# V's weights loaded by ScalarE's DMA queue, and V units of two blocks taken in turn

### What does this kernel compute?

```python
# x: 8 x 2048 x 1024, f32; one sequence for each core
v = einsum('bsd,ed->bse', x, w_v) + b_v          # 2048 x 1024 by 1024 x 1024
q, k = x w_q^T + b_q, x w_k^T + b_k              # 129 wide
attn = softmax(q [k_0; k]^T)
y = layernorm(x + (x + attn [v_0; v]))
W_eff = W + up_aux (lora_up (lora_down down_aux))
out = layernorm(y + y W_eff^T + b)
```

### What was edited?

SP issues the x pieces alone; ScalarE issues weight pieces 0 to 3 ahead of its table load, and each of weight pieces 4 to 7 after the cast that frees its buffer. TensorE takes, for each contraction pair, units 4 to 7 and then units 8 to 11 (once four evacuations are done), and units 12 to 15 one by one after that. VectorE's and GpSimd's programs stay as they are.

```diff
--- before.py
+++ after.py
@@ -162,17 +162,10 @@
             def load_x(k, slot):
                 sy.dma_start(STG[slot][:, :], xP_d[k, :, :]).then_inc(q_xp[k], 16)
 
-            def load_wv(k, slot):
-                sy.dma_start(STG[slot][:, :], wvP_d[k, :, :]).then_inc(q_wv[k], 16)
-
             for p in range(4):
                 load_x(p, p)
-                load_wv(p, 4 + p)
             for p in range(4):
                 load_x(4 + p, 8 + p)
-            for p in range(4):
-                sy.wait_ge(a_xp, p + 1)
-                load_wv(4 + p, p)
             for h in range(2):
                 sy.dma_start(WQS[:, 4 * h * WQ:4 * (h + 1) * WQ],
                              wqkP_d[h, :, :]).then_inc(q_wqk[h], 16)
@@ -294,21 +287,12 @@
                 for p in range(4):
                     te.wait_ge(v_xp, p + 1)
                     vblocks(range(4, 8), p)
-                for p in range(4):
                     te.wait_ge(a_wv, p + 1)
                     if p == 0:
-                        for c in (0, 1):
-                            for u in range(8, 12):
-                                if c == 0:
-                                    te.wait_ge(v_v, u - 7)
-                                vmm(u, c)
-                        for c in (0, 1):
-                            for u in range(12, 16):
-                                if c == 0:
-                                    te.wait_ge(v_v, u - 7)
-                                vmm(u, c)
-                    else:
-                        vblocks(range(8, 16), p)
+                        te.wait_ge(v_v, 4)
+                    vblocks(range(8, 12), p)
+                for u in range(12, 16):
+                    vunit(u)
 
             def vunit(u):
                 te.wait_ge(v_v, VPREV[u] + 1)
@@ -632,6 +616,12 @@
         @blk.scalar
         def _(ac):
 
+            def load_wv(k, slot):
+                ac.dma_start(STG[slot][:, :], wvP_d[k, :, :]).then_inc(q_wv[k], 16)
+
+
+            for p in range(4):
+                load_wv(p, 4 + p)
             ac.preload_act_table_set("natural_log_exp_and_others")
 
             def cast_wqk(h):
@@ -715,6 +705,8 @@
 
             for p in range(4):
                 cast_x(p, p)
+                ac.wait_ge(a_xp, p + 1)
+                load_wv(4 + p, p)
             for p in range(4):
                 cast_wv(4 + p)
             for h in range(2):
```

### What did one profiled run look like?

How to read it: one execution, slowest core, us unless ns; L and a number is a source line. 1 busy time by engine, 2 the same in 40 slices (tenths; PEclk the granted TensorE clock), 3 DMA queues, 4 the chain that set the end, 5 groups by cost and what they waited for, 6 DMA issues and landing times.

```text
span 287.6 us, 4371 instructions; the slowest of 8 cores (283.9 to 287.6 us)
## 1 busy us (share of the span) xinstructions
PE 274.2 (95%) x1316; PEld 118.4 (41%) x1316; DVE 183.9 (64%) x315; ACT 124.6 (43%) x203; POOL 167.6 (58%) x108
## 2 busy tenths in 40 slices
PE   7869999999999999999999999999999999999990
PEld 2324444443344443444444444444444444444450
DVE  0126319012867688797786877968778778654883
ACT  3211562132114423555644745547356564442463
POOL 0000000910499609999979779788697796978510
PEclk9997999999999999999999999999999999999997
DMA  6999999798299435265588387587687835531233
GB/s 166 298 316 339 318 346 329 95 141 130 22 296 344 77 73 111 59 90 146 155 136 206 90 187 192 100 219 128 141 215 77 214 109 109 148 103 34 44 150 147
DMA packets 63215, 47.45 MB, mean 165 GB/s; under 512 B 54070, under 2 KB 54074, under 8 KB 63192
## 3 DMA queue, kind: packets, MB, share of 16 engines
q1 hardware_dynamic: 57968, 40.27, 54.8%
q0 software_dynamic: 3008, 6.63, 10.7%
q10 hardware_dynamic: 2216, 0.28, 0.7%
HBM read 28.61 MB, written 8.40 MB: 129 GB/s over the span
## 4 chain that ended last, share of the span: by engine, by line
PE 85%; DMA 5%; DVE 4%; SPq 1%; DVEq 1%; issue 1%; ACT 1%; ACTq 0%
PE PB L394 39%; PE PB L270 18%; PE PB L407 14%; DMA stg<-wvP 5%; PE PB L365 5%; PE PB L263 2%; PE PB L261 2%; PE PB L368 2%; DVE ST L551 1%; DVE ring L548 1%; PE PB L384 1%; SPq L163 1%; DVEq L570 1%; PE PB L323 1%; SPq L166 1%
## 5 line engine op out<-in xcount | busy, mean ns | idle before, releaser
L394 PE MATMUL PB<-VH,pt 128*128 128x512 bf16 x512 | 113.5, 379 | 0.0
L394 PEld LDWEIGHTS PB<-VH,pt 128*128 128x128 bf16 x512 | 48.8, 98 | 60.3 <-issue 3.6
L270 PE MATMUL PB<-WV,XT 128*128 128x512 bf16 x256 | 59.5, 387 | 4.1 <-DVE WV L481 4.1
L407 PE MATMUL PB<-WEFF,x1t 128*128 128x512 bf16 x248 | 55.6, 379 | 0.0
L673 ACT ACTIVATE p<-PB,NM 128x2048 bf16<-128x2048 f32 x16 | 31.5, 1967 | 29.0 <-DVE NM L506 28.8
L497 DVE CAST VH<-PB 128x512 bf16<-128x512 f32 x32 | 21.1, 687 | 35.4 <-PE PB L270 35.4
L793 POOL TENSOR_TENSOR ring<-ring,VT 128x1024 f32<-128x1024 f32 x16 | 37.6, 2352 | 3.6 <-POOL VT L789 3.6
L270 PEld LDWEIGHTS PB<-WV,XT 128*128 128x128 bf16 x256 | 24.5, 99 | 36.8 <-issue 10.3
L801 POOL TENSOR_TENSOR ring<-ring,BB 128x1024 f32<-128x1024 f32 x16 | 37.7, 2353 | 2.7 <-POOL ring L798 0.5
L781 POOL TENSOR_TENSOR ring<-ring,BVB 128x1024 f32<-128x1024 f32 x16 | 37.7, 2354 | 0.3 <-POOL BVB L808 0.3
L502 DVE TENSOR_REDUCE M<-PB 128x1 f32<-128x2048 f32 x16 | 36.6, 2290 | 1.0 <-PE PB L368 1.0
(11 more groups left out here) (71 smaller groups left out, 198.5 us busy)
## 6 DMA issues: line engine op xcount, KB each, us to landing
stg<-xP SPq DMA_DIRECT2D x16, 512.0 KB, 17.1
out<-ring SPq DMA_DIRECT2D x15, 512.0 KB, 2.9
stg<-wvP SPq DMA_DIRECT2D x8, 512.0 KB, 14.6
ring<-x POOLq DMA_DIRECT2D x8, 512.0 KB, 9.7
ring<-x SPq DMA_DIRECT2D x8, 512.0 KB, 4.6
WEFF<-WT POOLq DMA_DIRECT2D x8, 256.0 KB, 10.4
WQS<-wqkP SPq DMA_DIRECT2D x2, 576.0 KB, 16.5
V0B<-v0b SPq DMA_DIRECT2D x1, 512.0 KB, 18.7
```

The lines of the kernel that those rows point to most:

```text
L270: return te.matmul(bank(VBANK[u]), XT[:, c * S + t * 128:c * S + (t + 1) * 128], WV[:, c * D + n * 512:c * D + (n + 1) * 512], start=(c == ...
L394: ins = te.matmul(bank(4 + n), PT[i % 4][:, c * 128:(c + 1) * 128], VH[:, c * D + n * 512:c * D + (n + 1) * 512], start=(c == 0), stop=(c ...
L407: ins = te.matmul(bank(6 + n), X1T[i % 4][:, c * 128:(c + 1) * 128], WEFF[:, c * D + n * 512:c * D + (n + 1) * 512], start=(c == 0), stop= ...
```

### How fast was the old version?

| what | value |
|---|---|
| time, median of 3 runs | 289.25 us (288.73 to 293.25) |
| the profiled execution's own time | 289.62 us |
| its span, slowest core | 287.6 us |
| TensorE matmul (PE) busy | 274.2 us, 95% |
| VectorE (DVE) busy | 183.9 us, 64% |
| ScalarE (ACT) busy | 124.6 us, 43% |
| GpSimd (POOL) busy | 167.6 us, 58% |
| x pieces (16 on SP's queue), issue to landing | 17.1 us median |
| weight pieces (8 on SP's queue), issue to landing | 14.6 us median |

### Faster or slower?

Run time went up by 2.8%.

The changed kernel took 297.77 us (median of 4 runs, 296.93 to 298.06), the kernel before beside it 289.58 us: a ratio of 1.0282 with a 95% interval of 1.0246 to 1.0318. The profiled execution took 297.75 us, its span on the slowest core 295.9 us, where before had 287.6. Busy times hardly moved (TensorE 274.7 us, VectorE 184.0, ScalarE 124.6, GpSimd 167.5): of the 8.3 us more of span, 7.8 are idle time of TensorE. One new wait of 8.2 us is the main part.

The account below looks back on a forecast made before the run. The start was taken to bound the kernel, where TensorE waits for the first x and weight pieces. V ending at 53.5 us against 45.28 adds 8.2 us to 289.25, giving 297.5 us, between 292.5 and 299.5.

Parts of the forecast that it names:

- the forecast 53.5: End of V on TensorE: 32.7 us plus 19.0 us for 88 matmuls and 1.8 us of clock, 8.2 us later.
- the start sets the end, and a shift of it reaches the end whole: TensorE from 45.28 us on: nearly always busy, so the 8.2 us shift of V's end reaches the kernel's end whole.
- the fourth weight piece lands about when it did: Weight transfers at the start: neither fewer nor smaller, so the fourth piece should land about when it did.
- the two queues share evenly and x piece 7 lands with the last weight piece, at 31.3 us: Transfers at the start: x piece 7, before twelfth of sixteen pieces, lands with the last weight piece, taken as 31.3 us.
- the late x piece and the new order make the wait together: TensorE in V: 24 matmuls no longer precede the fourth evacuation, which follows x piece 7's cast; x piece 7 lands at 31.3 us.
- cast and evacuation behind the late piece end at 32.7 us: VectorE after x piece 7 lands: its cast and the fourth evacuation add 1.4 us, to 32.7 us.
- the clock after the wait costs 1.8 us: TensorE's 88 matmuls behind the wait: low clock adds 1.8 us to 19.0 us, as after the wait before the change.
- the sum can start from the slowest core of before: End of V: 53.5 us set against 45.28 us before, 8.2 us later, added to 289.25 us.
- The case against the forecast: Transfers at the start: SP's larger share lands x piece 7 at 26.1 us; V ends 48.3, time 292.3 us; within 2%: 0.24.

### Why was the prediction right?

The forecast was 297.5 us, and 297.77 us were measured. The main cause of the outcome is one new wait: TensorE stands still for 8.16 us until four PSUM banks are free, because in VectorE's unchanged program the fourth evacuation of V stands behind the cast of x piece 7. With the four evacuations moved ahead of the casts of x pieces 5 to 7, and nothing else, the wait shrank to 0.51 us, V's first 16 units ended at 44.58 us instead of 54.20, and the ratio to the kernel before went to 0.9963, from 1.0282 on one chip and 1.0227 on another for the change as it was made.

That the mechanism was right is shown; that the number came within 0.3 us is in part luck. Two small misses nearly cancelled: V's first 16 units ended at 54.20 us, 0.7 later than the forecast 53.5, and 0.6 us of the shift was made up behind V. And on another chip, where the kernel before took 292.14 us, the same change cost 6.7 us and not 8.2.

- That the start sets the end, and a shift of it reaches the end whole: held nearly. V's first 16 units ended 8.92 us later on the slowest core and the span grew by 8.3 us; on the median core it was 11.4 us and 9.9 us, in part because on five cores the kernel before had waits of its own behind V, 0.5 to 2.3 us, that were gone after the change.
- That the fourth weight piece lands about when it did: held, about. Its cast began at 18.96 us on core 3, the slowest after the change; before, at 18.27 us on the same core and at 20.15 on core 1, the slowest then.
- That the two queues share evenly and x piece 7 lands with the last weight piece, at 31.3 us: held. The casts of the two began at 31.34 and 31.75 us. Before, x piece 7 was cast at 26.20 us. The Trainium skill, on the page "DMA: Bandwidth & Descriptors", section "Queues, rings and completion order", says that each DMA engine goes round between the queues it has work for; this trace agrees, with the 0.41 us between the two casts.
- That the late x piece and the new order make the wait together: shown. With the weights on ScalarE's queue and TensorE's order as before, TensorE waited 5.4 us in four pieces of at most 1.62 us on the slowest core, and the kernel lost 1.3 us; with TensorE's order changed and all pieces on SP's queue, x piece 7 was cast at 25.55 us, TensorE waited 4.68 us, in the end for weight piece 4, and the kernel lost 3.6 us. Both together cost 6.7 to 8.2 us, measured on other chips; whether that is more than the sum of 4.9 us is open.
- That cast and evacuation behind the late piece end at 32.7 us: held. TensorE went on at 32.78 us. The program waits there for all four evacuations at once, though three had ended by 29.01 us; with a wait for each unit six of the matmuls could have gone ahead, 1.3 us at 0.216 us each, by an estimate that no run tested.
- That the clock after the wait costs 1.8 us: too small. 88 matmuls took 21.42 us behind the wait, and 19.15 us when the wait was filled with matmuls of zeros and the granted clock stayed at 1.00: 2.3 us on that core, and 1.5 us of span on the median core of another chip between the wait as it is and the filled one. The time of the slowest core did not show it.
- That the sum can start from the slowest core of before, whose first 16 units of V ended at 45.28 us: held for the time, not for the other cores. That core had a wait of 2.73 us and a low clock that another core of the same execution didn't have, whose 104 matmuls ended at 41.72 us. Worked out from such a core the same sum gives 53.5 - 41.72 = 11.8 us, and that core's span did grow by 11.9 us; the time grew by 8.2 us because the old time already held the slowest core's own loss. The rows of the prediction are of that one core.

The case against the forecast, that SP's queue takes the larger share and x piece 7 lands at 26.1 us as before, did not come up.

### What carries over to other kernels?

When the consumer of a buffer is moved ahead in one engine's program, read the programs of the engines that free the buffer, for what stands ahead of the release there; here a line that the diff did not touch held the 8 us. Splitting the stream over two queues did not speed it up here, where the DMA engines were already busy (shares of 0.95 to 1.04; the cast of the last weight piece began at 31.75 us, before at 31.88), but it changed when each piece lands (x piece 7 was cast at 31.34 us and not at 26.20), and any program that counted on the old order has to be put in the new one. And before a sum is started from the slowest core's row, see whether the other cores have the same wait.

### What was not expected of the hardware?

With the weights on ScalarE's queue and TensorE's order as before, four waits in a row of 0.6 to 2.2 us, with 1.89 us of matmuls between them, left the granted clock at 1.00 in every stretch of 5 us from 20 to 40 us, on all eight cores. One wait of 2.73 us on the slowest core of the kernel before came with a clock of 0.66 in the stretch from 20 to 25 us. So one long wait cost more than the same time in pieces: 5.4 us in four waits left the 72 matmuls behind them at full rate (15.70 us), while with TensorE's order alone changed 4.68 us in one made 88 matmuls take 21.92 us instead of 19.15.
